# Two more of 32 expert sums in split precision, with a third buffer for the parts

**Trace summary.** One profiled execution on the slowest core, in us unless ns is written; L12 is line 12 of the kernel. 1 busy time (PEld: TensorE's weight loads), 2 busy tenths in 40 slices (PEclk: granted clock), 3 DMA queues, 4 the chain that ended last, 5 costly groups with the idle time before them and its releaser, 6 DMA issues.

```text
span 907.9 us, 10784 instructions
## 1 busy us (share of the span) xinstructions
PE 889.7 (98%) x3488; PEld 602.2 (66%) x3488; DVE 832.1 (92%) x1264; ACT 709.6 (78%) x822; POOL 628.3 (69%) x605
## 2 busy tenths in 40 slices
PE   6899999999999999999999999999999999999998
PEld 5566666667666666766667666666766766666664
DVE  5798989999998999999999898999999999998996
ACT  2677888787878878788787888878787886878884
POOL 3577677786766777577776767778577677846754
PEclk9899999999999999999999999999999999999999
DMA  7654353534435254352535435353452525424351
GB/s 227 192 116 83 70 116 69 129 71 102 96 70 114 62 127 93 73 111 62 128 69 118 103 61 114 70 124 74 94 105 65 125 55 129 93 47 85 67 105 35
DMA packets 35371, 87.32 MB, mean 96 GB/s; under 512 B 4221, under 2 KB 14529, under 8 KB 35314
## 3 DMA queue, kind: packets, MB, share of 16 engines
q0 software_dynamic: 18752, 66.33, 35.6%
q1 hardware_dynamic: 16562, 20.30, 7.1%
HBM read 29.47 MB, written 6.82 MB: 40 GB/s over the span
## 4 chain that ended last, share of the span: by engine, by line
PE 92%; DVE 3%; POOL 1%; DMA 1%; issue 1%; ACT 1%; DVEq 0%; POOLq 0%; ACTq 0%
PE acc L929 35%; PE z L834 13%; PE z L836 13%; PE z L835 13%; PE acc L835 3%; PE acc L836 3%; PE acc L834 3%; PE even L841 2%; DVE ring L715 2%; PE odd L893 1%; PE even L862 1%; PE odd L876 1%; PE odd L878 1%; PE odd L877 1%; PE odd L862 1%
## 5 line engine op out<-in xcount | busy, mean ns | idle before, releaser
L522 ACT ACTIVATE ring<-ring,cols 128x1024 f32<-128x1024 f32 x512 | 572.9, 1144 | 150.4 <-DVE ring L715 150.1
L715 DVE TENSOR_TENSOR ring<-z,w_raw 128x1024 f32<-128x1024 f32 x512 | 603.7, 1214 | 34.8 <-DMA ring<-ring 11.9
L415 POOL TENSOR_TENSOR ring<-ring 128x512 f32<-128x512 f32 x318 | 441.3, 1428 | 200.5 <-ACT ring L522 108.5
L929 PE MATMUL acc<-ring,w_sb 128*128 128x512 f32 x770 | 391.9, 592 | 0.0
L834 PE MATMUL z<-x_hi,w_hi 128*128 128x512 f32 x512 | 335.2, 655 | 2.0 <-DVE ring L715 1.7
L835 PE MATMUL z<-x_lo,w_hi 128*128 128x512 f32 x512 | 202.8, 396 | 0.0
L836 PE MATMUL z<-x_hi,w_lo 128*128 128x512 f32 x512 | 202.7, 396 | 0.0
L929 PEld LDWEIGHTS acc<-ring,w_sb 128*128 128x128 f32 x770 | 145.1, 188 | 36.8 <-issue 3.1
L834 PEld LDWEIGHTS z<-x_hi,w_hi 128*128 128x128 f32 x512 | 97.6, 191 | 83.3 <-issue 57.2
L835 PEld LDWEIGHTS z<-x_lo,w_hi 128*128 128x128 f32 x512 | 97.8, 191 | 74.6 <-issue 71.2
L627 DVE TENSOR_TENSOR s_lo<-ring,s_hi 128x512 fp32r<-128x512 f32 x127 | 115.1, 906 | 5.9 <-ACT s_hi L482 5.9
(11 more groups left out here) (129 smaller groups left out, 563.9 us busy)
## 6 DMA issues: line engine op xcount, KB each, us to landing
ring<-ring POOLq DMA_DIRECT2D x96, 512.0 KB, 4.6
w_raw<-gate_by_token SPq DMA_DIRECT2D x15, 512.0 KB, 3.6
out_h<-w_raw SPq DMA_DIRECT2D x15, 256.0 KB, 2.3
row_q_k_v_by_id<-ring SPq DMA_DIRECT2D x5, 448.0 KB
w_raw<-in_L_ffn_W SPq DMA_DIRECT2D x1, 2048.0 KB, 8.3
rows<-row_q_k_v_by_id,ids_now POOLq DMA_INDIRECT x60
ring<-in_L_tok_pe SPq DMA_DIRECT2D x2, 280.0 KB
row_q_k_v_by_id<-ring SPq DMA_DIRECT2D x5, 52.0 KB
```

What stands on the lines that cost most here:

```text
L415: pool.tensor_tensor(sum_slot(c), sum_slot(c), part_slot(c), ALU.add).then_inc(s_ok, 1)
L522: act.activation(both_slots(c), both_slots(c), ACT.Gelu, bias=b1_col[:, c:c + 1]).then_inc(g_ok, 1)
L715: dve.tensor_tensor(both_slots(c), both, gate_all[:, par], ALU.mult).then_inc(zs_ok, 1)
L929: mm = te.matmul(acc[par][:], w2_sb[:, c, :], sum_slot(c), **ends)
```

**Starting point.**

| | before |
|---|---|
| median time, us | 910.01 (910.0 to 910.19) |
| profiled execution: time, span, us | 909.7, 907.9 |
| TensorE (PE) busy | 889.7 us, 98% |
| VectorE (DVE) busy | 832.1 us, 92% |
| ScalarE (ACT) busy | 709.6 us, 78% |
| GpSimd (POOL) busy | 628.3 us, 69% |
| the chain that ended last | PE 92%, DVE 3%, others 1% each |

**Task.**

```python
logits = jnp.einsum('btd,de->bte', x, Wg)
probs = jax.nn.softmax(logits, axis=-1)
top_p, _top_i = jax.lax.top_k(probs, K)              # K = 2
top_p = top_p / jnp.sum(top_p, axis=-1, keepdims=True)
b2_sum = jnp.sum(b2, axis=0)
out = jnp.zeros_like(x)
for i in range(K):
    w_in = x * top_p[..., i:i + 1]
    h = jax.nn.gelu(jnp.einsum('btd,edf->ebtf', w_in, W1) + b1[:, None, None, :], approximate=False)
    out = out + jnp.einsum('ebtf,efd->btd', h, W2) + b2_sum
```

**Patch.** Chunks 10 and 26 join the eight that are split, and the buffers of `s_hi` and `s_lo` grow from two to three, counted on through the blocks. The weights of the split chunks are rounded in two pieces, eight chunks and then two. To have the room, the normalised table of the start and its transpose lie in parts of the ring that are free then.

```diff
-SPLIT_CHUNKS = range(3, CHUNKS, 4)
-SPLIT_BUFS = 2
+SPLIT_CHUNKS = tuple(sorted(tuple(range(3, CHUNKS, 4)) + (10, 26)))
+W2_RUNS = ((slice(0, 8), slice(3, CHUNKS, 4)), (slice(8, 8 + 2), slice(10, 27, 16)))
+W2_PLACE = tuple(range(3, CHUNKS, 4)) + (10, 26)
+SPLIT_BUFS = 3
...
-        tab_xn = sb("tab_xn", [tab_p, tab_tiles, D])
-        tab_xnT = sb("tab_xnT", [P, tab_tiles, tab_p])
+        tab_xn = ring_flat[0:tab_p, 0:tab_tiles * D].rearrange("p (j d) -> p j d", j=tab_tiles)
+        tab_xnT = ring_flat[:, PART_SLOTS * BLK:PART_SLOTS * BLK + tab_tiles * tab_p].rearrange(
+            "p (j r) -> p j r", j=tab_tiles)
...
+        def split_buf(b, n):
+
+            return (b * len(SPLIT_CHUNKS) + n) % SPLIT_BUFS
...
-                round_off(s_hi[:, n % SPLIT_BUFS, :], sum_slot(c), s_hi_ok)
+                round_off(s_hi[:, split_buf(b, n), :], sum_slot(c), s_hi_ok)
...
-            round_off(w2_hi[:], w2_sb[:, SPLIT_CHUNKS.start:SPLIT_CHUNKS.stop:SPLIT_CHUNKS.step, :], w2_hi_ok)
+            for part, chunks in W2_RUNS:
+                round_off(w2_hi[:, part], w2_sb[:, chunks, :], w2_hi_ok)
...
-            low(w2_lo[:], w2_sb[:, SPLIT_CHUNKS.start:SPLIT_CHUNKS.stop:SPLIT_CHUNKS.step, :], w2_hi[:], w2_hi_ok, 1, w2_lo_ok)
+            for n, (part, chunks) in enumerate(W2_RUNS):
+                low(w2_lo[:, part], w2_sb[:, chunks, :], w2_hi[:, part], w2_hi_ok, n + 1, w2_lo_ok)
...
-                    mm = passes(acc[par][:], w2_hi[:, n, :], w2_lo[:, n, :], s_hi[:, n % SPLIT_BUFS, :],
-                                s_lo[:, n % SPLIT_BUFS, :], **ends)
+                    mm = passes(acc[par][:], w2_hi[:, W2_PLACE.index(c), :], w2_lo[:, W2_PLACE.index(c), :], 
+                                s_hi[:, split_buf(b, n), :], s_lo[:, split_buf(b, n), :], **ends)
...
-                            te.wait_ge(w2_lo_ok, 1)
+                            te.wait_ge(w2_lo_ok, len(W2_RUNS))
```

More of the change, by code:

```diff
@@ L697, in s_low @@
                 n = SPLIT_CHUNKS.index(c)
-                low(s_lo[:, n % SPLIT_BUFS, :], sum_slot(c), s_hi[:, n % SPLIT_BUFS, :], s_hi_ok,
+                low(s_lo[:, split_buf(b, n), :], sum_slot(c), s_hi[:, split_buf(b, n), :], s_hi_ok,
                     b * len(SPLIT_CHUNKS) + (n + 1), s_lo_ok)
```

**Estimate beforehand.** TensorE was taken to bound the kernel where the change acts. The sum was 910.0 - 4.8 (32 swaps) + 0.3 (weight rounding at the start) = 905.5 us, with a range from 904.3 to 909.3 us.

**Outcome.** The kernel now needs 0.58% less time.

The kernel takes 904.36 us (903.73 to 905.05), against 910.01 before: 5.65 us less, a ratio of 0.9942 with a 95% interval of 0.9928 to 0.9956. The profiled execution took 903.73 us with a span of 901.9 us. All lines from the helpers on move down by about ten: L834 to L836 are now L845 to L847, L929 is L940, L627 is L637, L715 is L725, L482 is L491.

The account below looks back on a forecast made before the run.

Parts of the forecast that it names:

- 0.15 us per swap: TensorE, two more sums per block: three fp32r passes replacing one float32 matmul save about 0.15 us each, 4.8 us for 32.
- about 1 us per block left: VectorE, each block: added subtractions of 1.8 us fit into about 3.2 us of idle time, some 1 us left.
- The rival: VectorE's idle time is mostly forced by order; half of 29 us lands on TensorE: about 919.5 us; slower-by-over-0.2% chance 0.11.
- the term of 29 us: VectorE, whole kernel: 32 more subtractions of 0.91 us each, 29 us in all or 1.8 us per block.
- The step that failed: Whole-kernel sum: 910.0 us changes only by the swaps' 4.8 us gain and 0.3 us more at the start.
- 0.3 us at the start: Kernel start: rounding two more weight chunks adds an estimated 0.3 us.
- The third buffer: Buffers of the split sums' parts: a third takes no wait away that the rows show; no term in the sum.

**Why the prediction was right in its time and sign, and where its sum was not.**

The forecast was 905.5 us (904.3 to 909.3), and the kernel takes 904.36 us, just inside the lower end of the range.

**The main cause.** TensorE sets the pace of the steady part (busy 115.00 of 115 us), and a sum as three fp32r passes takes less of its time than as one float32 matmul: the two swapped steps of a block went from 1.55 and 1.56 us to 1.39 us each. That is 0.33 us per block. With the three passes alone put on TensorE (fed with the parts of the hidden layer's input, so that the two sums are left out of the result) and no parts made for them, the block was the changed kernel's (53.52 against 53.51 us), and with the parts made and the float32 matmul kept, a block gained nothing beyond what the new places in memory give (53.83 us). Over the whole kernel the swap, with all that it costs, is worth 3.6 us: with eight sums and the rest of the change the kernel took 907.99 us. The prediction had 0.15 us per swap and 4.8 us for 32 of them; a swap in the steady part gives 0.16 to 0.17 us.

**The added work on VectorE and ScalarE fits in the steady part.** The prediction said so, with about 1 us per block left. Making the parts alone left the block at 53.83 us, where the same layout with eight sums had 53.84. The rival, that half of 29 us of subtractions lands on TensorE, falls: it gave about 919.5 us (its own sum, 910.0 + 14.5 - 4.8, comes to 919.7). But the term of 29 us was itself too large: the subtractions' time rose by 11.5 us. The mean that was used, 906 ns, held long ones, and the change moved some of them. In the kernel before, VectorE's subtraction of chunk 3 (here in block 7; start, length, engine, line) began just behind a sum of GpSimd:

```profile
429.36 1.74 DVE L627 TENSOR_TENSOR s_lo<-ring,s_hi 128x512 fp32r<-128x512 f32 x1
```

```profile
429.27 1.28 POOL L415 TENSOR_TENSOR ring<-ring 128x512 f32<-128x512 f32 x1 [2.49 <-DMA ring<-ring]
```

and after the change it begins ahead of it:

```profile
427.20 0.68 DVE L637 TENSOR_TENSOR s_lo<-ring,s_hi 128x512 fp32r<-128x512 f32 x1
```

```profile
427.71 1.34 POOL L424 TENSOR_TENSOR ring<-ring 128x512 f32<-128x512 f32 x1 [2.47 <-DMA ring<-ring]
```

Begun 0.09 us behind GpSimd's sum it takes 1.74 us, begun 0.51 us ahead of it 0.68 us. All subtractions of the kernel before divide so: 42 of the 127 began while a sum of GpSimd ran, and took 1.35 us on average; the other 85 took 0.68 to 0.70 us each. The Trainium skill has this in "SBUF — State Buffer", section "SBUF: two separate sides": a VectorE operation with two inputs from SBUF and a GpSimd operation that reads SBUF share a port pair as an exclusive lock, held for the whole instruction by whichever starts first. These rows agree with it. The 11.5 us are a net figure: against the kernel with the passes alone, where TensorE's order in time is already the new one, the 32 added subtractions raise VectorE's time in them from 106.5 to 126.6 us.

**The step that failed: that nothing but the swap and 0.3 us at the start moves TensorE's time.** It failed at two places, which pull in opposite directions.

The first is the places in memory. The prediction took the moved table for room and gave it no term. With the table put into the ring and nothing else changed, the kernel took 908.52 us (909.95 before) and a block 53.83 us against 53.97; with two unused tensors in the table's old places it took 910.24 us and a block 53.97 us. So 0.13 us of the 0.46 us per block, 2.1 us in 16 blocks, come from where the tensors lie; the medians of these kernels and of the one with eight sums show 1.4 to 2.1 us.

The second is the first two blocks and the end, where the added work does not fit for nothing. In block 0 of the change, the subtraction of chunk 10 stands ahead of a scaling that TensorE then waits for; VectorE's rows, and TensorE's:

```profile
64.84 0.68 DVE L637 TENSOR_TENSOR s_lo<-ring,s_hi 128x512 fp32r<-128x512 f32 x1
...
66.33 1.22 DVE L725 TENSOR_TENSOR ring<-z,w_raw 128x1024 f32<-128x1024 f32 x1
```

```profile
67.61 0.50 PE L845 MATMUL z<-x_hi,w_hi 128*128 128x512 f32 x1 [0.68 <-DVE ring L725]
```

This step and the one behind it take 4.58 us, against 4.30 us in the kernel before and 4.31 us with the passes alone. The three kernels that make the ten parts all show it (4.57 or 4.58 us), the five others do not (4.29 to 4.31). In block 1 of the change two more steps are longer than in its later blocks, 1.71 and 1.67 us against 1.55 and 1.50; what they wait for was not followed. At the end, one more subtraction stands ahead of VectorE's last sums: with the parts not made, these started 0.91 us earlier than in the change.

**The third buffer.** The prediction gave it no term, as it takes no wait away that the rows of the kernel before show. That is true of eight sums and says nothing of ten. With ten sums and two buffers the kernel took 908.87 us: ScalarE's rounding waits for a mix (12.9 us in 14 waits), the key copy stands behind it, and TensorE's step with the scores takes 2.28 us in place of 2.04. Without the third buffer most of the gain would be gone.

**The weights at the start.** The prediction put 0.3 us on rounding two more weight chunks. In the changed kernel the second piece takes 0.41 us on ScalarE and 0.42 us on VectorE, and is done 7.4 us before the first sum is mixed. No cost of it shows in the time: of two kernels with eight sums and the table in the ring, the one with the second piece (and a third buffer) took 907.99 us and reached block 2 at 144.62 us, the one without it took 908.52 us and reached it at 144.86 us. That is less than the scatter of the start: the kernel before and the one with its places kept, alike in all that follows, are 1 us apart there.

**What adds up.** Sixteen blocks at 0.46 us would be 7.4 us. Between the two profiled executions (spans of 907.9 and 901.9 us) 1.4 us of it are missing: block 2 starts 0.25 us later than before, where two blocks should have made it 0.92 us earlier, and from the start of block 14 to the end the kernel takes 115.18 us against 115.87, 0.69 us less and not 0.92. The medians differ by 5.65 us. The forecast came so close by luck: two omissions, the places (about 2 us of gain) and the first blocks and the end (a loss of 1 to 2 us), nearly cancelled.

**What to carry to other kernels.**

Where an engine is busy all the time at full clock, price a swap from one step of its own timeline, start to start, and check that the other engines take the added work without a later start of that engine. When buffers are added to make room for such a swap, look at what stands behind the waiting instruction in its queue: here the cost of too few buffers came through an unrelated copy. A change that also moves tensors should be split, one kernel with the moved tensors alone and one with padding in the old places, before its whole gain is put down to the arithmetic. And what holds in the steady blocks is to be checked again in the first ones and at the end, where another engine can set the pace.

**What the runs showed that was not expected.**

The place of tensors in SBUF changes TensorE's pace, and with it the time from one fp32r pass to the next. Over blocks 2 to 13, the time from the start of a hidden tile's second pass to the start of its third has a mean of 232.8 ns before and 232.7 ns with two unused tensors keeping the old places, but 230.5 ns with the table in the ring alone, 384 passes each. In the kernel before it runs from 225 to 236 ns and repeats chunk by chunk: near 229 ns in chunk 10 and near 236 ns in chunk 1 in each of these blocks. Not every distance shrinks: the one from the first pass to the second grew from 495.2 to 496.4 ns on average, and it takes all of a block's distances together to make the 0.13 us. The two pieces of a float32 matmul hardly move (428.8 and 428.4 ns apart). Which of the moved tensors matters, and how, was not tried.

For matmuls back to back the Trainium skill ("TensorE: Matmul & The Clock Gate", section "Wait — 56ns, not 53.3ns?") gives 215.7 ns from start to start at 512 columns, at 2.4 GHz. At a granted clock of 1.00 the float32 pieces here, about 428 ns, are close to twice that; the fp32r passes, at 230 to 233 ns, are not, and for them the measured figure stands.
